# Row clears issued by GpSimd, a normalisation moved ahead of two square roots, and two residual sums moved to GpSimd

## The diff under test

The 52 clears leave the sync queue; GpSimd issues 13 of them in each of groups 0 to 3, after it has copied the next group's values and before it splits the next group's first maxima. In the retention block ScalarE normalises chunks 2 and 3 (the second batch) before the two square roots of batches 2 and 3 and no longer after them. The sums of batches 2 and 3 after layer 0 move from VectorE (steps 0 and 2) to GpSimd (steps 0 and 1, behind the decayed operands of the step).

```diff
@@ sync queue: attend(layer), loop over g
-                    if layer == 0 and 0 <= g < 4:
-                        clear_rows(range(CLEARS * g // 4, CLEARS * (g + 1) // 4))
-
-            def clear_rows(pieces):
-
-                if pieces[0] == 0:
-                    sp.wait_ge(stacks_clear, 1)
-                for i in pieces:
-                    sp.dma_start(rows_dram.rearrange("(p a) d -> p (a d)", p=P)[:, i * CLEAR:(i + 1) * CLEAR],
-                                 wt[0][:, 0:CLEAR]).then_inc(rows_clear, 16)
@@ GpSimd
+            def clear_rows(pieces):
+
+                for i in pieces:
+                    pool.dma_start(rows_dram.rearrange("(p a) d -> p (a d)", p=P)[:, i * CLEAR:(i + 1) * CLEAR],
+                                   wt[0][:, 0:CLEAR]).then_inc(rows_clear, 16)
@@ GpSimd: attend(layer), loop over g
                     if g + 1 < GROUPS:
                         values(layer, g + 1)
+                    if layer == 0 and 0 <= g < 4:
+                        clear_rows(range(13 * g, 13 * g + 13))
                     if b is not None and gi < 2:
                         residual(layer, 2 * b + gi)
@@ GpSimd: retain()
+                def add_batch(b):
+
+                    pool.wait_ge(x_halved, CHUNKS)
+                    pool.wait_ge(y_loaded[b], 32)
+                    pool.wait_ge(x_summed, b)
+                    xs = x[:, b * KT * D:(b + 1) * KT * D]
+                    chain.link(pool.tensor_tensor(xs, xs, y_sb[:, b, 0, :], ALU.add))
+                    pool.tensor_tensor(xs, xs, y_sb[:, b, 1, :], ALU.add).then_inc(x_summed, 1)
+
                 for n in range(STEPS):
                     decayed_z(n)
                     decayed_u(n)
+                    if n < 2:
+                        add_batch(n + 2)
@@ ScalarE: retain()
+                for c in (2, 3):
+                    normed(1, c)
                 std(11, batch(2, 2))
                 std(12, batch(2, 2))
-                for c in (2, 3):
-                    normed(1, c)
@@ VectorE: retain()
-                    if n == 0:
-                        add_batch(0, 2)
-                    elif n == 1:
+                    if n == 1:
                         batch_stats(2)
                         scales(2, 5)
                     elif n == 2:
                         twice_normed(slice(0, KT), 6, next_scaled)
-                        add_batch(0, 3)
```

## The computation

```python
x = x + 0.5 * ffn(layernorm(x))          # layer 0
x = x + retention(layernorm(x))
x = x + 0.5 * ffn(layernorm(x))          # layer 1

def ffn(x):                              # H=16 heads of 8, E=8 experts, F=512, K=2
    h = ln(x, g1, b1)
    attn = softmax((h @ Wq) @ (h @ Wk).T / sqrt(8))         # by head
    x = x + (attn @ (h @ Wv)) @ Wo
    xt = ln(x, g2, b2)
    wts, idx = top_k(softmax(xt @ Wg), 2); wts /= wts.sum()
    ye = gelu(xt @ W1[e] + b1[e]) @ W2[e] + b2[e]           # by expert e
    return x + sum(wts * ye[idx])

def retention(x):
    D = tril(0.96875 ** (i - j))
    return ((x @ wq) @ (x @ wk).T * D) @ (x @ wv)
```

## The kernel as it stood

| what | value |
|---|---|
| time, median of 3 (lowest, highest) | 1864.12 us (1863.53, 1865.08) |
| profiled execution: its own time, its span | 1861.23 us, 1859.4 us |
| mean granted TensorE clock | 0.962 of full speed |
| busy: TensorE, VectorE, ScalarE, GpSimd | 90%, 80%, 75%, 36% |
| the 52 clears on the sync queue: issued from, to, median of one | 120.5 us, 259.3 us, 1.017 us |
| waits of TensorE for the load of the turned maxima, up to 420 us | 14.2 us in 3 waits, longest 8.2 us |
| waits of TensorE for normalised chunks (`az`), 880 to 1120 us | 8.2 us in 3 waits, longest 6.0 us |
| waits of TensorE for the transposed copy `rzt`, 880 to 1120 us | 6.8 us in 4 waits, longest 3.5 us |

### Profiler output for the unedited kernel

How to read it: one execution, slowest core, us unless ns; L and a number is a source line. 1 busy time by engine, 2 the same in 40 slices (tenths; PEclk the granted TensorE clock), 3 DMA queues, 4 the chain that set the end, 5 groups by cost and what they waited for, 6 DMA issues and landing times. The chain is left out here.

```text
span 1859.4 us, 41181 instructions
## 1 busy us (share of the span) xinstructions
PE 1671.3 (90%) x15334; PEld 730.1 (39%) x15334; DVE 1480.3 (80%) x2251; ACT 1388.0 (75%) x2699; POOL 677.9 (36%) x1059
## 2 busy tenths in 40 slices
PE   4799979999999999899586899999999999998994
PEld 2222212222222224899564222232222222238894
DVE  4899878999999992544576999999999999925544
ACT  4499868999999988444344699999998999984441
POOL 3700013243334314476435600133433243243762
PEclk9899989999999999999798999999999999999997
DMA  3344441011112103477303211111110121024775
GB/s 117 113 149 145 151 143 49 25 50 38 27 41 55 33 8 111 151 242 242 128 1 102 88 26 26 32 50 25 50 38 25 36 60 34 8 84 158 235 238 204
DMA packets 102072, 164.47 MB, mean 88 GB/s; under 512 B 38080, under 2 KB 61120, under 8 KB 101872
## 3 DMA queue, kind: packets, MB, share of 16 engines
q1 hardware_dynamic: 92784, 143.07, 25.1%
q0 software_dynamic: 9088, 18.76, 2.8%
HBM read 98.29 MB, written 57.42 MB: 84 GB/s over the span
## 5 line engine op out<-in xcount | busy, mean ns | idle before, releaser
L1186 DVE TENSOR_REDUCE nmax<-ps 128x2 f32<-128x1024 f32 x1024 | 1177.8, 1219 | 87.8 <-PE ps L1798 86.7
L964 ACT ACTIVATE pbuf<-ps 128x512 f32<-128x512 f32 x2048 | 1107.0, 597 | 105.5 <-PE ps L1784 84.8
L1813 PE MATMUL ps<-pbuf,vst 128*32 128x256 f32 x8192 | 658.8, 394 | 25.1 <-ACT ct L941 25.1
L1784 PE MATMUL ps<-qs,ks 51*128 51x512 bf16 x2048 | 411.5, 390 | 16.2 <-DMA qs<-nm_scratch 14.2
L1798 PE MATMUL ps<-ks,qs 48*128 48x512 bf16 x2048 | 398.9, 386 | 30.0 <-DVE nmax L1186 25.0
L1813 PEld LDWEIGHTS ps<-pbuf,vst 128*32 128x32 f32 x8192 | 164.6, 108 | 393.0 <-issue 220.3
L1784 PEld LDWEIGHTS ps<-qs,ks 51*128 51x128 bf16 x2048 | 103.7, 93 | 443.8 <-ACT pbuf L964 380.3
L1013 ACT ACTIVATE mh<-ps,wt 128x256 f32<-128x256 f32 x312 | 126.1, 470 | 145.9 <-PE ps L1921 145.9
L618 POOL CAST nm<-negm 128x16 bf16<-128x16 f32 x64 | 13.0, 203 | 511.3 <-DVE negm L1194 511.1
L761 POOL DMA_INDIRECT y_scratch<-ysb,goes x156 | 151.1, 969 | 84.5 <-DVE ysb L1541 49.3
L1921 PE MATMUL ps<-mx,wt 128*128 128x256 f32 x624 | 151.7, 387 | 3.1 <-DVE mx L1523 3.1
(11 more groups left out here) (256 smaller groups left out, 1127.5 us busy)
## 6 DMA issues: line engine op xcount, KB each, us to landing
wt<-in_w SPq DMA_DIRECT2D x78, 578.0 KB
rows_scratch<-wt SPq DMA_DIRECT2D x52, 417.5 KB, 5.0
part_scratch<-qkv SPq DMA_DIRECT2D x32, 384.0 KB, 2.6
ks<-part_scratch SPq DMA_DIRECT2D x384, 32.0 KB
qs<-part_scratch SPq DMA_DIRECT2D x384, 32.0 KB
xt<-rows_scratch SPq DMA_DIRECT2D x78, 130.0 KB
qkv<-y_scratch SPq DMA_DIRECT2D x16, 512.0 KB, 7.2
qkv<-ct SPq DMA_DIRECT2D x240, 16.0 KB
```

The costliest lines, as they stand in the source:

```text
L964: act.activation(pbuf[:, step % 3, u, :], ps[:, s_bank(i), :], ACT.Exp, scale=SCALE).then_inc(s_taken, 1)
L1186: dve.tensor_reduce(nmax[:, half, kh, 4 * j + 2 * u:4 * j + 2 * u + 2], ps[:, bank:bank + 2, :], AX.X, ALU.max, negate=True).then_inc(max_ ...
L1784: mm(ps[:, bank, :], ks[G % 3][rows, u // 2, s % 8 * P:(s % 8 + 1) * P], qs[G % 3][rows, u // 2, s // 8 * 512:s // 8 * 512 + 512], start=True,
L1813: last = mm(ps[32 * u:32 * u + 32, PV_BANK, cut], vst[G % 2][:, s % 8, u, :], pbuf[:, (G * 16 + s) % 3, u, cut], start=(s % 8 == 0 and par ...
```

## Expected

It took the bound to be the row maxima's path through GpSimd and three sync-queue transfers, for which TensorE waits. Terms 22 + 3 + 1.5 = 26.5 us, 1864.1 - 26.5 = 1837.6 us; predicted 1837.5 us, range 1831 to 1850.

## Timing with the edit

The kernel now needs 0.93% less time.

| | before | after |
|---|---|---|
| time, median (lowest, highest) | 1863.82 us (1857.73, 1865.08), 4 runs | 1845.46 us (1844.62, 1846.48), 4 runs |
| ratio after / before, 95% interval | | 0.9907 [0.9886, 0.9929] |
| the same, measured again in other rounds | 1860.33 us, 9 runs | 1838.19 us (1835.38, 1844.47), 5 runs |
| ratio, 95% interval | | 0.9877 [0.9856, 0.9898] |
| profiled execution: its own time, its span | 1861.23 us, 1859.4 us | 1846.48 us, 1844.7 us |

The change makes the kernel faster by 17.3 us in the first series (0.0093 of 1863.82) and by 22.9 us in the second. The gain is under 2%, but neither interval reaches 1.

The account below looks back on a forecast made before the run.

Parts of the forecast that it names:

- 22 us back, 3 us left for shared DMA bandwidth: Layer 0's nine half-groups: at most 25.4 us to win by moving the clears, 22 expected back, 3 left for bandwidth.
- the pace that was assumed: GpSimd in layer 0: plain writes cost about as much as indirect ones, 13 take 18 us; next split a microsecond or two late.
- The normalisation, moved ahead of two square roots: End of the retention block, ScalarE: normalisations fall into idle time, scaled copy starts at 996.2, not 999.23; 3 us.
- The two batches of sums of expert outputs: Retention block: sums leave VectorE, whose late copy costs TensorE 3.47 us; about 5 us a batch on GpSimd; 1.5 us counted.
- The way to the other side: Layer 0: plain writes cost GpSimd three times indirect ones, delaying every split; about 1878 us; chance of slower 0.04.

## Looking back

### Why the prediction came near and where it missed

The prediction was 1837.5 us in a range of 1831 to 1850 us; 1845.46 us was measured first and 1838.19 us in a second series. The direction and the main cause held; the largest term of its sum was too big. It forecast a gain of 26.5 us, and 17.3 and 22.9 us were measured. That the second series ended within 1 us of the forecast is in part luck: in those rounds the kernel before took 1860.33 us, 3.8 us less than the 1864.1 us from which the forecast started.

The main cause is that the clears left the sync queue. With the clears alone moved to GpSimd the kernel took 1845.43 us against 1861.22 us, a ratio of 0.9926 [0.9907, 0.9945] or 13.8 us. What they cost before is seen in the sync queue. This is the kernel before, at the turn from group 1 to group 2: GpSimd finishes the split of the maxima, the sync queue works, and TensorE waits for the maxima here and, longer, later on. The lines stand by engine.

```profile
165.98 0.22 POOL L621 TENSOR_TENSOR nm<-negr,nm 128x16 bf16<-128x16 f32 x1
...
162.19 12.57 SPq L523 DMA_DIRECT2D rows_scratch<-wt  x13
174.81 2.22 SPq L442 DMA_TRANSPOSE nmt<-nm  x1
179.72 0.34 SPq L446 DMA_DIRECT2D nm_scratch<-nmt  x1
181.25 1.54 SPq L451 DMA_DIRECT2D qs<-nm_scratch  x2
...
184.24 0.61 PE L1784 MATMUL ps<-qs,ks 51*128 51x512 bf16 x2 [3.06 <-DMA qs<-nm_scratch]
...
277.51 0.61 PE L1784 MATMUL ps<-qs,ks 51*128 51x512 bf16 x2 [8.20 <-DMA qs<-nm_scratch]
```

The queue needed 12.57 us to issue 13 clears, and the transposition behind them started 8.6 us after its data were ready (174.81 - 166.20). TensorE then waited 3.06 us, and later as long as 8.2 us. The Trainium skill, "DMA: Bandwidth & Descriptors", section "Issuing engines are not separate DMA queues", says that transfers started by different engines run on the same 16 engines and interleave, and that starting them on several saves only the sequencer's time, which is usually small beside the transfer. The traces agree on both halves: the gain comes from the sequencer's 12.57 us a group taken out of the way, and the bytes still cost something, as shown below. But the sequencer's time was not small here: the bytes of 13 clears filled the transfer engines for about 15 us.

The wait costs TensorE more than its own length. These are the nine half-groups between the first and the tenth context copy (ScalarE's copy of a half-group's weighted values), with the same matmuls: layer 0 and layer 1 of the kernel before, and layer 0 of the kernel after. The columns are the window, its length, the busy us of TensorE, of its weight loads, VectorE, ScalarE and GpSimd, TensorE's mean granted clock, DMA share and GB/s.

```profile
112.86:306.93 194.07, 173.71 (x1752) 44.71 (x1748) 168.02 (x164) 161.44 (x302) 24.23 (x58) 0.93 0.40 142
1070.51:1239.19 168.68, 164.36 (x1752) 44.73 (x1750) 166.89 (x165) 161.19 (x301) 24.07 (x58) 1.00 0.12 31
117.97:290.54 172.57, 164.29 (x1752) 43.48 (x1748) 167.14 (x164) 161.53 (x301) 45.02 (x97) 1.00 0.38 127
```

Of the 25.4 us that layer 0 lost before against layer 1, 16.0 us are idle time of TensorE (20.4 against 4.3 us), and 9.4 us are longer matmuls at a lower granted clock. Behind the wait of 3.06 us the granted clock was 0.50, the lower of its two levels (1.2 GHz), until 190 us, and a pair of score matmuls took 0.61 us and not 0.39. With the clears on GpSimd the clock stayed at 1.00 in this trace. The prediction took the 25.4 us as a whole and did not see this part.

The step that missed is "22 us back, 3 us left for shared DMA bandwidth" as the whole account of the clears. For the nine half-groups from which it was worked out it held: they went from 194.07 to 172.57 us, 21.5 us back and 3.9 us left. But the change also put 13 clears into group 0 (the first of the 16 groups of heads), ahead of the first context copy, where there had been none, and for that the sum had no term: it lost about 5 us there. Over more traces, the tenth context copy moved from 306.9 to 310.6 us (three kernels with clears on the sync queue) to 290.5 to 291.6 us (three with 13 clears a group on GpSimd): 17.6 us between the means, and 13.8 us by the times of the clears alone (15.8 us between their medians). Two losses separate the 17.6 us from the 25.4 us. The first context copy came at 117 to 118 us in place of 112 to 113 us. And the nine half-groups behind it took 172.6 to 174.0 us, not the 168.7 us that they take in layer 1 with no clears.

The loss in group 0 hangs on the pace that was assumed. The prediction took a plain write to cost GpSimd as much as an indirect one, so that 13 would spread over 18 us and perhaps delay its next split. They took 7 us, and the next split was never held up. In exchange the transfers stood in a heap. The kernel after, group 0, timelines of GpSimd, the sync queue and TensorE:

```profile
93.02 1.19 SPq L442 DMA_TRANSPOSE nmt<-nm  x1
...
93.27 7.19 POOL L602 DMA_DIRECT2D rows_scratch<-wt  x13
...
97.22 0.34 SPq L446 DMA_DIRECT2D nm_scratch<-nmt  x1
...
103.87 2.02 SPq L451 DMA_DIRECT2D qs<-nm_scratch  x2
...
110.78 0.60 PE L1790 MATMUL ps<-qs,ks 51*128 51x512 bf16 x2 [5.06 <-DMA qs<-nm_scratch]
```

The same stretch in windows of 5 us (PEclk, DMA share and GB/s at the end):

```profile
95.00:100.00 5.00, 5.00 (x58) 1.55 (x56) 5.00 (x5) 4.91 (x10) 5.00 (x11) 1.00 0.98 351
100.00:105.00 5.00, 5.00 (x56) 1.58 (x52) 5.00 (x6) 4.83 (x10) 0.46 (x1) 1.00 1.02 379
105.00:110.00 5.00, 0.73 (x10) 0.16 (x8) 1.97 (x2) 1.04 (x2) 0.00 (x0) 0.95 0.91 346
```

The transfer engines are full for 15 us (DMA share 0.91 to 1.02). The store of the maxima, 12 KB, is followed by the load that depends on it 6.65 us later (103.87 - 97.22); without clears in group 0 the distance was 1.4 us. That the loss of group 0 belongs to this heap is shown: with the clears in groups 1 to 4, or with 6 and 7 at a time, the first context copy is back at 113.0 and 113.1 us. TensorE's own wait is no measure of it: it was 5.06, 5.20 and 2.74 us in the three kernels with 13 clears here, as TensorE came to the wait sooner or later, but it ended at 110.7 or 110.8 us in all three. Neither variant was faster beyond its interval (0.9895 [0.9879, 0.9912] and 0.9908 [0.9891, 0.9926] against 0.9907 and 0.9877 for the whole change). With the clears in groups 1 to 4 the later groups lost more; why the two bursts gained nothing is not shown.

A part of the 3.9 us that the nine half-groups still lose can be seen in the kernel after, behind the clears of group 3. The sync queue, ScalarE and TensorE:

```profile
218.35 5.69 SPq L468 DMA_DIRECT2D qkv<-ct  x4
...
229.51 0.60 ACT L950 ACTIVATE ct<-ps 128x512 f32<-128x512 f32 x1 [1.12 <-issue]
...
230.25 0.64 PE L1819 MATMUL ps<-pbuf,vst 128*32 128x256 f32 x8 [1.66 <-ACT ct L950]
```

The context itself leaves by small transfers on the sync queue. Their issue took 5.69 us while the clears were under way, 2.69 us without them; the next context copy then started 1.12 us late, and TensorE waited 1.66 us for it. By the program that copy waits until the context before it has been sent; the profile names no releaser ("issue"), so this link is argued and not shown. The rest of the clears' remaining cost is not settled.

The normalisation, moved ahead of two square roots at the end of the retention block, was sized at 3 us: the scaled copy that TensorE waits for would start when the second square root ends. It did (the copy started 4.10 us after the block's last result, 7.19 us before), and with this edit alone the kernel gained 2.6 us, ratio 0.9986 [0.9974, 0.9998], which is hardly clear of the noise. Single traces cannot confirm it: from the tenth context copy to the scaled copy eight traces took between 688.4 and 694.5 us, the kernel before 692.3 and the kernel after 692.6 us.

The two batches of sums of expert outputs, moved to GpSimd, were sized at 1.5 us, with GpSimd's slower pace set against VectorE's relief. With both retention edits and the clears left on the sync queue the gain was 5.2 us, 0.9972 [0.9958, 0.9987], so about 2.6 us may fall to the sums; the intervals of the two kernels overlap. The waits agree: TensorE waited 4.5 us for the retention block's transposed copies in the traces of three kernels with the sums on GpSimd, and 6.7 or 6.8 us in three without. The pace was judged well (4.7 us a batch for an estimate of 5); the delay of the decayed operands was small, 0.53 us in one wait.

The way to the other side, a plain write that costs GpSimd three times an indirect one, did not occur: it cost a little over half as much, 0.54 us against 0.97 us.

What a single trace would have told wrongly: in the first profiled execution layer 1's start stage took 76.69 us at a mean granted clock of 0.80, 5.4 us more than before, and looked like a price of the earlier start. In a second execution of the same kernel it took 72.27 us at 0.91; without the two retention edits it took 71.28 and 71.29 us, so by the second execution about 1 us of it may be theirs. What lowers the clock in one of them was not found.

### What to carry to other kernels

Before bulk transfers are moved to another queue, size two things apart: what their issue holds up in the old queue (the wait of the small transfer behind them, from the timeline), and what their bytes will hold up on the shared engines at the new place. A queue that issues faster than the engines drain makes a heap (here 13 writes issued in 7.2 us that filled the engines for 15 us), and a short chain of dependent small transfers must pass it: one link of it took 6.65 us in place of 1.4 us. Look for the group with the least time between the chain and its use, and for bulk transfers that the move puts where there were none. Where executions scatter by half a per cent, take a loss in one trace for the change's only after a second trace shows it.

### What the runs showed of the hardware

A plain write of 417.5 KB from 128 partitions cost GpSimd 0.54 us to issue, an indirect write 0.96 us and the same plain write on the sync queue 1.02 us (medians, the last two from the kernel before). From GpSimd the plain writes landed 2.7 to 12.4 us after issue, median 7.2 us; from the sync queue 2.5 to 6.1 us, median 5.0 us. By the page's packet counts a clear made 80 packets on GpSimd's queue ((13248 - 9088) / 52) and 144 on the sync queue ((92784 - 85296) / 52).

The small transfers of the maxima keep their usual landing time, but have a longer tail while clears run from the other queue. The view of that tensor, before and after, min, median and max:

```profile
DMA to landing us min/median/max: 1.4/1.4/3.3
```

```profile
DMA to landing us min/median/max: 1.4/1.4/6.6
```

The Trainium skill, "DMA: Bandwidth & Descriptors", section "SWDGE vs HWDGE vs iDMA", says that the two kinds of queue feed different internal queues of a transfer engine, which takes them by turns. A separate queue is no free lane by that rule, and the maximum of 6.6 us for a transfer that alone takes 1.4 us agrees.
